# Local attention: loads issued at the last use of each buffer, with four result slots

## What was changed

The semaphore of q and k becomes two, and the one function that loaded q, k and x becomes three. At the third tile of a group, ahead of the wait for that tile's result, the queue waits for the scores of the group's last item and issues the loads of q and k of the next turn, then waits for x plus bias to be ready and loads x. Behind the third tile's store it waits for the last weighing of values and loads v. The fourth tile's store follows. Results have four slots in `xo` rather than two, each with a semaphore.

```diff
--- before.py
+++ after.py
@@ -863,6 +863,7 @@
     KEYS = GROUP + WINDOW
     DV = DH + 1
     CT = 32
+    OUT_SLOTS = 4
     with Stage(nc, name) as s:
         ident, zeroed, ident_ready = s.sb("ident", [P, P]), s.sem("zeroed"), s.sem("ident_ready")
         identb, zeroedb = s.sb("identb", [P, P], BF16), s.sem("zeroedb")
@@ -883,20 +884,20 @@
         rden = s.sb("rden", [P, 2, HG])
         att = s.sb("att", [P, 2, D])
         attt = s.sb("attt", [P, CK, P])
-        xo = s.sb("xo", [P, 2, D])
+        xo = s.sb("xo", [P, OUT_SLOTS, D])
         ps_s = s.ps("ps_s", [P, 2, HG, P])
         ps_p = s.ps("ps_p", [P, 2, HG, P])
         ps_o = s.ps("ps_o", [P, GROUP])
         ps_b = s.ps("ps_b", [P, GROUP])
         ps_w = s.ps("ps_w", [P, GROUP])
         ps_y = s.ps("ps_y", [P, GROUP])
-        qk_loaded, v_loaded, x_loaded = (s.sems(n, 2) for n in ("qk_loaded", "v_loaded", "x_loaded"))
+        q_loaded, k_loaded, v_loaded, x_loaded = (s.sems(n, 2) for n in ("q_loaded", "k_loaded", "v_loaded", "x_loaded"))
         xb_ready, o_cleared = s.sems("xb_ready", 2), s.sem("o_cleared")
         (scored, topped, less_top, expd, p_turned, p_out, pv_done, o_out, o_back, inverted, att_done) = (
             s.sem(n) for n in ("scored", "topped", "less_top", "expd", "p_turned", "p_out", "pv_done", "o_out",
                                "o_back", "inverted", "att_done"))
         w_turned, w_out, w_done, x_out = (s.sem(n) for n in ("w_turned", "w_out", "w_done", "x_out"))
-        x_stored = s.sems("x_stored", 2)
+        x_stored = s.sems("x_stored", OUT_SLOTS)
         block = s.block()
         xv = x.rearrange("(u k i p) c -> u k p i c", p=P, i=TILES, k=2)
         ov = out.rearrange("(u k i p) c -> u k p i c", p=P, i=TILES, k=2)
@@ -943,16 +944,22 @@
             sp.dma_start(wo_sb[:, :, :], wo_t.rearrange("(k p) f -> p k f", p=P)).then_inc(w_loaded, 16)
             sp.dma_start(bo_sb[:, :], bass.AP(bo.tensor, bo.offset, [[0, P], [1, D]])).then_inc(w_loaded, 16)
 
-            def load_q_k_x(k, u):
+            def load_q(k, u):
                 batch, col = u_batch(u), u_col(u)
                 for n, copies, left, right in STACK_RUNS:
                     sp.dma_start(qs[n * DH:(n + copies) * DH, k, :, :],
                                  stack_rows(qk, 0, left, copies, 0, H, batch, col + (PAD + k * GROUP), GROUP))\
-                        .then_inc(qk_loaded[k], 16)
+                        .then_inc(q_loaded[k], 16)
+
+            def load_x(k, u):
+                sp.dma_start(xg[:, k, :, :], xv[u, k, :, :, :]).then_inc(x_loaded[k], 16)
+
+            def load_k(k, u):
+                batch, col = u_batch(u), u_col(u)
+                for n, copies, left, right in STACK_RUNS:
                     sp.dma_start(ks[n * DH:(n + copies) * DH, k, :, :],
                                  stack_rows(qk, 1, right, copies, 0, H, batch, col + k * GROUP, KEYS))\
-                        .then_inc(qk_loaded[k], 16)
-                sp.dma_start(xg[:, k, :, :], xv[u, k, :, :, :]).then_inc(x_loaded[k], 16)
+                        .then_inc(k_loaded[k], 16)
 
             def load_v(k, u):
 
@@ -963,28 +970,42 @@
                                  .rearrange("(w p) c -> p w c", p=P)).then_inc(v_loaded[k], 16)
 
             for k in range(2):
-                load_q_k_x(k, 0)
+                load_q(k, 0)
+                load_k(k, 0)
+                load_x(k, 0)
                 load_v(k, 0)
+
+            GROUP_ITEMS = TILES * PER_TILE
 
             def turn(t, last):
                 tiles_out = [sp.snap(t * TT + i + 1) for i in range(TT)]
+                group_turn = None if last else sp.snap(t + 1)
+                scores = [None if last else sp.snap(t * ITEMS + (k + 1) * GROUP_ITEMS) for k in range(2)]
                 ahead = None if last else sp.snap(t + 1)
                 for i in range(TT):
+                    k = i // TILES
+                    if i % TILES == 2 and not last:
+
+                        sp.wait_ge(scored, scores[k])
+                        load_q(k, ahead)
+                        load_k(k, ahead)
+
+                        sp.wait_ge(xb_ready[k], group_turn)
+                        load_x(k, ahead)
                     sp.wait_ge(x_out, tiles_out[i])
-                    sp.dma_start(ov[t, i // TILES, :, i % TILES, :], xo[:, i % 2, :])\
-                        .then_inc(x_stored[i % 2], 16)
-                    if i % TILES == TILES - 1 and not last:
-
-                        k = i // TILES
-                        load_q_k_x(k, ahead)
+                    sp.dma_start(ov[t, k, :, i % TILES, :], xo[:, i % OUT_SLOTS, :])\
+                        .then_inc(x_stored[i % OUT_SLOTS], 16)
+                    if i % TILES == 2 and not last:
+
+                        sp.wait_ge(pv_done, scores[k])
                         load_v(k, ahead)
 
             turn(0, False)
             with sp.Fori(1, turns - 1) as t:
                 turn(t, False)
             turn(turns - 1, True)
-            for slot in range(2):
-                sp.wait_ge(x_stored[slot], 16 * turns * TILES)
+            for slot in range(OUT_SLOTS):
+                sp.wait_ge(x_stored[slot], 16 * turns * TT // OUT_SLOTS)
 
         @block.gpsimd
         def _(pool):
@@ -1052,9 +1073,9 @@
                 dve.wait_ge(w_done, tiles(t, i))
                 dve.wait_ge(xb_ready[(i // TILES) % 2], group_turns(t, i))
 
-                if valid(i - 2):
-                    dve.wait_ge(x_stored[i % 2], (t + i // TT) * (16 * TT // 2) + (i % TT) // 2 * 16)
-                nc.vector.tensor_tensor(xo[:, i % 2, :], ps_y[:, 0:D], xb[:, (i // TILES) % 2, i % TILES, :], ALU.add)\
+                if valid(i - OUT_SLOTS):
+                    dve.wait_ge(x_stored[i % OUT_SLOTS], (t + i // TT) * (16 * TT // OUT_SLOTS) + (i % TT) // OUT_SLOTS * 16)
+                nc.vector.tensor_tensor(xo[:, i % OUT_SLOTS, :], ps_y[:, 0:D], xb[:, (i // TILES) % 2, i % TILES, :], ALU.add)\
                     .then_inc(x_out, 1)
 
             emit(dve, (("max", 0), ("weigh", 4)), (("add", 6),), {"max": maximum, "weigh": weigh, "add": add_x})
@@ -1099,13 +1120,14 @@
             pe.wait_ge(mask_steps, 5)
             pe.wait_ge(o_cleared, 1)
             pe.wait_ge(w_loaded, 32)
-            n_qk = 16 * 2 * len(STACK_RUNS)
+            n_qk = 16 * len(STACK_RUNS)
 
             def score(t, n, valid):
                 i, hg = n // PER_TILE, n % PER_TILE
                 k = i // TILES
                 if n % (TILES * PER_TILE) == 0:
-                    pe.wait_ge(qk_loaded[k], t * n_qk + n_qk)
+                    pe.wait_ge(q_loaded[k], t * n_qk + n_qk)
+                    pe.wait_ge(k_loaded[k], t * n_qk + n_qk)
 
                 if valid(n - 2):
                     pe.wait_ge(less_top, items(t, n - 2))
```

## The program it belongs to

```python
q = (x @ Wq.T).reshape(b, l, h, dh)
xp = jnp.pad(x, ((0, 0), (p, p), (0, 0)))
k = (xp @ Wk.T).reshape(b, l + 2 * p, h, dh)
v = (xp @ Wv.T).reshape(b, l + 2 * p, h, dh)
win_idx = jnp.arange(l)[:, None] + jnp.arange(w)[None, :]
scores = jnp.einsum('blhd,blwhd->blhw', q, k[:, win_idx]) * scale
attn = jax.nn.softmax(scores, axis=-1)
out = jnp.einsum('blhw,blwhd->blhd', attn, v[:, win_idx]).reshape(b, l, d)
return out @ Wo.T + bo          # and x is added to this
```

## Where the time went without the edit

| what | value |
|---|---|
| time, median of 3 runs | 2748.25 us (2746.76 to 2749.93) |
| the profiled execution's own time | 2747.04 us |
| its span in the profile | 2745.3 us |
| TensorE (PE) busy | 2434.2 us, 89% |
| VectorE (DVE) busy | 1753.3 us, 64% |
| ScalarE (ACT) busy | 1561.2 us, 57% |
| mean granted clock of TensorE | 0.947 |
| first and last score matmul of the stage start at | 146.8 and 477.1 us |

### Its profile

One profiled execution on the slowest core, in us unless ns is written; L12 is line 12 of the kernel. 1 busy time (PEld: TensorE's weight loads), 2 busy tenths in 40 slices (PEclk: granted clock), 3 DMA queues, 4 the chain that ended last, 5 costly groups with the idle time before them and its releaser, 6 DMA issues. The chain is left out here.

```text
span 2745.3 us, 55834 instructions
## 1 busy us (share of the span) xinstructions
PE 2434.2 (89%) x17253; PEld 1427.8 (52%) x17316; DVE 1753.3 (64%) x5647; ACT 1561.2 (57%) x3230; POOL 106.0 (4%) x110
## 2 busy tenths in 40 slices
PE   7677778799978499999999999999999998799998
PEld 4355555466655244444544454444544454457666
DVE  6466667222227388888888888888888887522221
ACT  3355556233314277777777777777777776523322
POOL 2300000000003100000000000000000000000000
PEclk9888898899989799999999999999999999899999
DMA  6677674411116589988888898888888897531100
GB/s 183 186 137 143 105 142 88 135 47 46 31 51 197 164 270 272 267 261 269 270 255 258 259 271 258 255 265 268 271 247 264 248 272 234 158 104 39 46 16 16
DMA packets 472943, 498.74 MB, mean 182 GB/s; under 512 B 115972, under 2 KB 432824, under 8 KB 472760
## 3 DMA queue, kind: packets, MB, share of 16 engines
q1 hardware_dynamic: 472760, 496.64, 64.7%
HBM read 276.27 MB, written 220.21 MB: 181 GB/s over the span
## 5 line engine op out<-in xcount | busy, mean ns | idle before, releaser
L1598 DVE TENSOR_REDUCE ca_top<-ca_ps 128x1 f32<-128x512 f32 (+3 forms) x896 | 501.4, 584 | 40.6 <-PE ca_ps L1779 37.1
L1714 ACT ACTIVATE ca_pt<-ca_ps 128x512 f32<-128x512 f32 (+3 forms) x896 | 430.3, 528 | 81.4 <-PE ca_ps L1810 69.2
L1779 PE MATMUL ca_ps<-ca_ks,ca_qs 96*128 96x512 bf16 (+3 forms) x1408 | 415.1, 338 | 42.1 <-DVE ca_top L1614 22.8
L1859 PE MATMUL ca_ps_o<-ca_pt,ca_vh 128*17 128x512 f32 (+3 forms) x2560 | 389.8, 546 | 1.1
L1725 ACT ACTIVATE ca_p<-ca_p,ca_negtop 128x384 f32<-128x384 f32 (+2 forms) x512 | 309.8, 605 | 30.5 <-DVE ca_negtop L1619 29.7
L1810 PE MATMUL ca_ps<-ca_qs,ca_ks 99*128 99x512 bf16 (+3 forms) x896 | 267.1, 345 | 21.8 <-DVE ca_pt L1392 16.6
L1614 DVE CUSTOM_DVE_ANT_0 ca_p<-ca_ps,ca_bias 128x384 f32<-128x384 f32 (+2 forms) x512 | 270.6, 528 | 22.2 <-issue 21.8
L1788 PE MATMUL ca_ps<-ca_ident,ca_p 128*128 128x128 f32 x1440 | 250.3, 280 | 19.6 <-ACT ca_p L1725 11.2
L1686 ACT ACTIVATE ca_r_sb<-ca_ps 128x512 f32<-128x512 f32 x256 | 153.0, 599 | 116.5 <-PE ca_ps L1755 114.6
L1779 PEld LDWEIGHTS ca_ps<-ca_ks,ca_qs 96*128 96x128 bf16 x1408 | 133.3, 98 | 163.3 <-DVE ca_top L1614 42.2
L1686 ACT ACTIVATE ca_wt<-ca_ps 128x512 f32<-128x512 f32 x192 | 115.6, 602 | 155.6 <-PE ca_ps L1766 153.4
(11 more groups left out here) (212 smaller groups left out, 3788.1 us busy)
## 6 DMA issues: line engine op xcount, KB each, us to landing
ca_bias<-bias_rows SPq DMA_DIRECT2D x256, 384.0 KB, 4.3
prob_rows<-ca_p SPq DMA_DIRECT2D x256, 384.0 KB, 4.4
bias_rows<-ca_r_sb SPq DMA_DIRECT2D x256, 256.0 KB, 4.1
ca_w<-prob_rows SPq DMA_DIRECT2D x256, 256.0 KB, 3.8
qk_a<-pa_parts SPq DMA_DIRECT2D x32, 384.0 KB, 2.6
qk_b<-pb_parts SPq DMA_DIRECT2D x32, 384.0 KB, 2.7
wa_vh<-v_a SPq DMA_DIRECT2D x16, 544.0 KB, 16.1
wa_ks<-qk_a SPq DMA_DIRECT2D x8, 864.0 KB, 14.5
```

What stands on the lines that cost most here:

```text
L1598: nc.vector.tensor_reduce(top[:, m % 2, c:c + 1], ps[:, bank, 0:far[c][1]], AX.X, ALU.max)\
L1714: nc.scalar.activation(pt[:, PT_AT[g % GPH] + b, q0:GROUP], ps[:, bank, q0:GROUP], ACT.Exp)\
L1779: nc.tensor.matmul(ps[:, bank, 0:keys], qs[0:STACK, k, i * P:(i + 1) * P], ks[0:STACK, k, k0:k0 + keys], start=True, stop=True).then_inc(b ...
L1859: done = nc.tensor.matmul(ps_o[strip * CT:strip * CT + DV, q0:GROUP], left, right[:, q0:GROUP], start=strip not in strips[:n], stop=strip ...
```

## A guess before measuring

The prediction took TensorE to pace local attention, with groups delayed by loads. From 2748 us it took 23 for waits for k and 15 for half clock, giving 2710, then 2705 with part of other waits; 8 in 10 between 2686 and 2722.

## On the chip

The kernel needs nearly the same time, 0.44% less.

| | before | after |
|---|---|---|
| median of 8 runs each | 2750.36 us (2737.56 to 2753.22) | 2738.02 us (2728.20 to 2741.46) |
| the profiled execution's own time | 2747.04 us | 2732.72 us |
| its span | 2745.3 us | 2730.9 us |
| PE busy, whole span | 2434.2 us | 2425.3 us |
| mean granted clock | 0.947 | 0.952 |

The ratio is 0.9956, with a 95% interval of 0.9940 to 0.9972: 12 us faster, where 43 us were forecast. The direction was right, the size was not.

The account below looks back on a forecast made before the run.

Parts of the forecast that it names:

- TensorE paces the pipeline: Local attention: TensorE sets the pace while its data are in place, 8.1 us a tile, 32.4 us a group.
- the loads need 29.6 us and fit in a group's 32.4: Local attention: loads issued at the last score need 29.6 us and have 32.4 us, so they fit, narrowly.
- the longest issue wait of the score line: Local attention: this 9.3 us wait, ending as transfers run out, was counted as waiting for k and expected to go.
- 22.7 us less idling: Local attention: TensorE's waits for k go, 13.4 us after the first load plus the 9.3 us issue wait.
- stretches at half clock: Local attention: half-clock stretches after waits for k go with those waits, about 15 us over six groups.
- issue waits ahead of the value matmuls stay: Local attention: these 16.1 us remain, since they fall where the DMA engines are full, as long as before.
- the 5 us that were to come from a part of them: Local attention: part of the other waits also goes, taking the forecast from 2710 to 2705 us.
- The other side: Local attention: near-unbroken transfers lengthen issue waits and stuck stores hold slots, 8 us a group lost, 2760 us; slower 0.03.
- stores behind the loads hold the slots: Local attention, part of the opposing case: stores queued behind loads keep result slots; main forecast expected no hold-up, four slots giving 32 us.

## Looking back

### Why the gain was 12 us and not 43

The change gained what it removed, TensorE's waits for k: 13.4 us of them went and 3.9 us of other waits were added, so that TensorE idled 9.7 us less in the stage. The main cause that no more came: most of the time that a group takes beyond its computation is TensorE waiting for its own program while the loads fill the DMA engines, and the change moves the loads without making them fewer. With q, k and v not reloaded at all, and every TensorE instruction kept, the issue waits fell from 38.4 to 9.2 us, the stage from 346.5 to 308.8 us and the kernel to 0.9803 of before, against 0.9956 for the change. That it is the program and not late data is shown by the same loads with nobody waiting for them (0.9958, 41.5 us of issue waits), by 64 matmuls put ahead of the stage, which moved the stops to other instructions, and by the packets of instructions, one of which landed 1.3 to 2.8 us before the end of each issue wait of over 1 us, before and after the change.

- That TensorE paces the pipeline, at 8.1 us a tile at full clock, held: a tile took 8.10 us in the changed kernel, under full DMA traffic.
- That the loads need 29.6 us and fit in a group's 32.4 held: no wait for k is left after the first load, and 13.4 us of it were removed.
- That the longest issue wait of the score line, 9.3 us, is a wait for the loads too and goes with them is the step that failed. It ended as the transfers ran out, which fits a late load and a late block of instructions alike. It was the loop's jump: in the kernel before it ended 2.3 us after a packet of instructions had landed; the same place idled 7.36 and 8.19 us in the changed kernel, the second time amid four transposes that have no wait between them; it idled 7.96 and 9.27 us when nobody waited for any reload, 4.28 and 1.32 us without reloads, and with the loop written out the time between the loads issued on either side of the jump shrank from 50.4 to 38.7 us. The early loads now begin just at the jump, and it idles 15.6 us in place of 10.4; how much depends on the build, as with the code shifted it was 6.0 us with the old load place and 6.3 us with the new one. Forecast were 22.7 us less idling; 9.7 us came.
- That stretches at half clock go with the waits, about 15 us, came in one pair of profiles and not in the other. After the idling behind the jump the granted clock stood at 0.50, the 1.2 GHz level; in the stage it rose from 0.87 to 0.92 and TensorE's busy time fell by 12.3 us. But with 64 tiny matmuls ahead of the stage in both kernels, which only shift the code, clock and busy time stayed equal (0.89; 284.1 and 285.5 us). One profile of each does not settle this term: between the runs of one and the same kernel, the shifted changed one, the clock of the whole span went from 0.949 to 0.955 and the time from 2743.08 to 2726.91 us. The granted clock fell behind waits for instructions, and these waits stayed.
- That issue waits ahead of the value matmuls stay held: 16.1 us before, 12.5 after. That all issue waits were of this kind was missed, and the 5 us that were to come from a part of them did not: in all they went from 34.5 to 38.4 us. The other side, on which they would grow by more than the waits for k fall, showed only in these 3.9 us.
- That stores behind the loads hold the slots did not show: VectorE, which waits for a free slot, has no wait for a store in its list, with two slots or with four.

The idling saved came out alike in two pairs of profiles, 9.7 us as built and 10.3 us with both codes shifted. What the whole kernel gains is less sure: 12.3 us between the medians as built, clear of noise, and 4 us with both codes shifted, where the intervals of the ratios overlap. The second pair ran in another session, in which the kernel before took 2741.20 us, not 2750 to 2753. Whether the smaller gain is the shift, the session or scatter stays open.

The Trainium skill, page "Runtime: NRT & Kernel Launch", section "Instruction fetch mechanics", says that an engine's program streams in blocks of 16 KiB, fetched through DMA, and that a taken branch outside the fetched window stalls. The traces agree: the instruction queue q8 carries 74 packets with 1.21 MB, 16 KB each, and the jump idles 5.6 us without reloads. It also holds crossing into a new block for mostly hidden; without reloads the trace agrees, with full DMA engines the measurement decides: 1 to 5 us at a time in straight code.

### What to carry to other kernels

- Look where an idle gap lies in the program: a gap inside a burst with no wait in it was the instruction stream here, whatever else ended at that moment, and the packets of the instruction queue say so: each such gap in the kernel before and the changed one ended within 2.8 us after one had landed. A wait that ends as the transfers run out is not yet a wait for their data.
- Moving a transfer earlier removes the wait for its data, not what its traffic does to others. Where full DMA engines and long code meet, fewer bytes, or no jump under the loads, can be worth more: the changed kernel stood 0.4% below the kernel before, without reloads 2%, and with the loop written out 1.3%, of which 11.7 us of one profile are tied to the jump.
- A gain of a few tenths of a per cent in such a kernel should be tried once more with the code shifted and in another session, always beside the kernel before: here that kernel alone took 2752.98 us in one session and 2741.20 us in another, a difference as large as the gain.

### What the runs showed of the hardware

- Behind the loop's jump TensorE idled 5.6 us without reloads and 6.0 to 17.2 us with them, by the build; in straight code 1 to 5 us at a time, some of it at the same instruction in both turns of the loop.
- Such a stop ended 1.3 to 1.9 us after a packet of instructions had landed, behind the jump up to 2.8 us after (nineteen stops of over 1 us in the kernel before and the changed one).
- Matmuls were not slowed by full DMA engines: 8.10 us a tile before the change, and under full DMA engines after it.
- The packet of instructions that ended the 8.19 us of idling took about 1.6 us of one DMA engine. What held it up ahead of that, the profile does not show. The Trainium skill, page "DMA: Bandwidth & Descriptors", section "Queues, rings and completion order", says that a DMA engine takes turns between queues, a packet at a time; no run here shows the order within an engine.
